# Two expert blocks of 16 token tiles instead of three, with the routing steps put in another order

### What is the reference?

```python
    h = _L0_tok_ref(x, ...)                       # patches -> mish gate * inner -> W3 + position code
    h = h + _L0_attn_ref(_layernorm(h), ...)
    h = h + _L0_ffn_ref(_layernorm(h), ...)

    # _L0_attn_ref, per sequence: the largest row norm sets the scale of the scores
    x_norm = jnp.sqrt(jnp.sum(x * x, axis=-1))
    bmax = jnp.max(x_norm, axis=1).reshape(b, 1, 1, 1)
    scale = 1.0 / (a * bmax + EPS)
    attn = jax.nn.softmax(ALPHA * score * scale, axis=-1)

    # _L0_ffn_ref, E = 32, TOP_K = 2
    sel = jax.nn.sigmoid(xt @ expert_sel.T)
    sel_val, sel_idx = jax.lax.top_k(sel, TOP_K)
    w = jnp.zeros((T, E)).at[jnp.arange(T)[:, None], sel_idx].add(sel_val)
    h = jax.nn.relu(jnp.einsum('td,edh->teh', xt, keys))
    out = jnp.einsum('teh,te,ehv->tv', h, w, values)
```

### Which lines change?

The groups form two blocks of four groups (16 tiles), which makes 16 + 16 = 32 chunks. The first sums are taken up after chunk 24 instead of 20. The routing step `d_route` is split into `d_slots` and `d_rows`, and in the loop the copy `d_bT` of the scaled rows (which the scores of the next group wait for) is called between them; the choice of the units moves behind both. The norms of the last sequences (`seq_norms(2)`, `t_bm(2)`, `seq_norms_out(2)`) spread over the iterations g = 3 and g = 4. The row that TensorE makes for the expert table moves behind the first scores of the next iteration. In the last part, the steps of groups 6 and 7 stand elsewhere among the chunks.

```diff
-    GB = (3, 3, 2)
+    GB = (4, 4)
-    COMBINE_AT = 20
+    COMBINE_AT = 24
...
ScalarE, last part
             store_chunk(0)
+            e_sel(G - 1)
             f_h(2)
             f_y(1)
-            e_sel(G - 1)
+            e_rstd2(G)
             f_xT(4)
             store_chunk(1)
-            e_rstd2(G)
...
+            f_h(4)
+            f_y(3)
             e_sel(G)
-            for n in range(4, CHUNKS):
+            f_xT(6)
+            store_chunk(3)
+            for n in range(5, CHUNKS):
...
VectorE
             def d_route(g):
 
+                d_slots(g)
+                d_rows(g)
+
+            def d_slots(g):
+
...
                 dve.tensor_tensor(prod[:, :, :, :], hot[:, :, ts, :],
...
+            def d_rows(g):
+
+                ts = slice(GT * g, GT * g + GT)
                 dve.wait_ge(S["route_read"], g + 1)
                 dve.tensor_reduce(posf[:, :, ts], prod[:, :, :, :], AX_X, ALU.add).then_inc(S["slot_sums"], 1)
...
+            gate_out(GROUPS - 2)
+            d_cc(0)
             gate_inner(GROUPS - 1)
-            d_cc(0)
-            gate_out(GROUPS - 2)
...
                     d_ln2_apply(g - 1)
+                if g == 4:
+                    seq_norms_out(2)
                 if nxt:
                     d_cx(g + 1)
...
                 d_o(g, 1)
-                if g == 3:
-                    seq_norms_out(2)
...
+                if g >= 2:
+                    d_slots(g - 2)
+                if nxt:
+                    d_bT(g + 1)
+                if g >= 2:
+                    d_rows(g - 2)
                 if g - 3 in LAST:
                     d_chosen(LAST.index(g - 3))
-                if g >= 2:
-                    d_route(g - 2)
-                if nxt:
-                    d_bT(g + 1)
...
             d_route(G - 2)
+            if G - 2 in LAST:
+                d_counts(LAST.index(G - 2))
             key_copy(2)
             key_copy(3)
             d_ln2(G)
+            key_copy(4)
+            d_ln2_apply(G)
             d_top(G - 1)
-            d_ln2_apply(G)
-            key_copy(4)
-            d_route(G - 1)
             key_copy(5)
...
             d_top(G)
+            key_copy(6)
+            d_route(G - 1)
+            key_copy(7)
...
             d_route(G)
-            key_copy(7)
+            key_copy(8)
             d_units(BLOCKS - 1)
...
-            key_copy(8)
+            key_copy(9)
+            key_copy(10)
             d_etab(BLOCKS - 1)
-            for n in range(9, CHUNKS):
+            for n in range(11, CHUNKS):
...
TensorE
             t_bt(0, 0)
             t_bt(0, 1)
-            embed(GROUPS - 2)          (moved up, before t_bt(0, 0))
...
                 t_s(g, 0)
+                if g - 4 in LAST:
+                    t_row(LAST.index(g - 4))
...
                     t_a2(g + 1)
+                    if g == 4:
+                        t_bm(2)
...
-                if g == 3:
-                    t_bm(2)
...
-                if g - 3 in LAST:
-                    t_row(LAST.index(g - 3))
...
             t_s(G, 0)
+            if G - 4 in LAST:
+                t_row(LAST.index(G - 4))
...
-            t_route(G - 1)             (moved from before f_m1(4) to behind f_m2(4))
...
-            t_route(G)                 (moved from before f_m1(6) to behind f_m2(5))
```

More of the change, by code:

```diff
@@ L1098, in _ @@
             d_ln2(G)
+            key_copy(4)
+            d_ln2_apply(G)
             d_top(G - 1)
-            d_ln2_apply(G)
-            key_copy(4)
-            d_route(G - 1)
             key_copy(5)
             if G - 2 in LAST:
-                d_units(LAST.index(G - 2))
+                d_begun(LAST.index(G - 2))
+                d_chosen(LAST.index(G - 2))
             d_top(G)
+            key_copy(6)
+            d_route(G - 1)
+            key_copy(7)
             if G - 2 in LAST:
                 d_etab(LAST.index(G - 2))
-            key_copy(6)
-            if G - 1 in LAST:
-                d_units(LAST.index(G - 1))
             d_route(G)
-            key_copy(7)
+            key_copy(8)
             d_units(BLOCKS - 1)
-            if G - 1 in LAST:
-                d_etab(LAST.index(G - 1))
-            key_copy(8)
+            key_copy(9)
+            key_copy(10)
             d_etab(BLOCKS - 1)
-            for n in range(9, CHUNKS):
+            for n in range(11, CHUNKS):
                 key_copy(n)
-                if n - 9 in range(BLOCKS):
-                    d_pos_y(n - 9)
+                if n - 11 in range(BLOCKS):
+                    d_pos_y(n - 11)
                 if n in combine_after:
@@ L1224, in t_bt @@
                 if g == 4:
+                    pe.wait_ge(S["bm_s"], 4 * 2 + 1)
+                if g == 5:
                     pe.wait_ge(S["bm_dve"], 3)
@@ L1369, in t_bm @@
                 pe.wait_ge(S["bm_s"], 4 * (i + 1))
+                if i == 2:
+                    pe.wait_ge(S["xT_copied"], NORM_GROUPS[i] + 1)
                 pe.transpose(banks[bank][:, c + P:c + P + n], seqmax_b[0:n, :], ident[0:n, 0:n])\
@@ L1389, in _ @@
             t_n2(1)
+            embed(GROUPS - 2)
             t_bt(0, 0)
             t_bt(0, 1)
-            embed(GROUPS - 2)
             for g in range(GROUPS - 1):
@@ L1494, in _ @@
             f_tp(3)
+            t_l(G - 1)
             f_m1(2)
             f_m2(1)
-            t_l(G - 1)
             f_tp(4)
@@ L1501, in _ @@
             t_x2(G)
-            t_route(G - 1)
             f_tp(5)
-            t_l(G)
             f_m1(4)
             f_m2(3)
-            if G - 2 in LAST:
-                t_row(LAST.index(G - 2))
+            t_l(G)
             f_tp(6)
@@ L1511, in _ @@
             f_m2(4)
+            t_route(G - 1)
+            if G - 2 in LAST:
+                t_row(LAST.index(G - 2))
             f_tp(7)
-            if G - 1 in LAST:
-                t_row(LAST.index(G - 1))
-            t_route(G)
             f_m1(6)
             f_m2(5)
+            t_route(G)
             f_tp(8)
@@ L1520, in _ @@
             f_m2(6)
+            f_tp(9)
+            f_m1(8)
+            f_m2(7)
             t_row(BLOCKS - 1)
-            for n in range(8, CHUNKS):
+            for n in range(9, CHUNKS):
                 if n + 1 < CHUNKS:
```

### What did one profiled run look like?

One profiled execution on the slowest core, in us unless ns is written; L12 is line 12 of the kernel. 1 busy time (PEld: TensorE's weight loads), 2 busy tenths in 40 slices (PEclk: granted clock), 3 DMA queues, 4 the chain that ended last, 5 costly groups with the idle time before them and its releaser, 6 DMA issues.

```text
span 299.8 us, 9332 instructions
## 1 busy us (share of the span) xinstructions
PE 249.4 (83%) x3173; PEld 212.6 (71%) x3173; DVE 194.3 (65%) x833; ACT 179.6 (60%) x379; POOL 150.8 (50%) x165
## 2 busy tenths in 40 slices
PE   7999997999999799989899799899999888850000
PEld 3455566888898688868799798799999877840000
DVE  3668898579797939898986777862354635532220
ACT  2379988777878467856545535667777665630000
POOL 5604420021127472747476477501777567777760
PEclk9999999999999879999999869999999999995555
DMA  6999996000001010104445457867999989873230
GB/s 162 347 386 401 331 297 185 2 3 2 4 10 57 21 55 11 58 18 129 120 130 155 145 147 233 258 185 206 268 267 269 279 231 271 244 215 101 61 104 10
DMA packets 69789, 47.81 MB, mean 159 GB/s; under 512 B 6384, under 2 KB 65392, under 8 KB 69488
## 3 DMA queue, kind: packets, MB, share of 16 engines
q1 hardware_dynamic: 44528, 28.35, 31.4%
q10 hardware_dynamic: 21120, 10.49, 12.0%
q0 software_dynamic: 4096, 8.40, 9.6%
HBM read 24.14 MB, written 23.07 MB: 157 GB/s over the span
## 4 chain that ended last, share of the span: by engine, by line
PE 60%; DVE 13%; issue 6%; POOL 5%; DMA 5%; ACT 5%; SPq 3%; POOLq 0%; DVEq 0%; ACTq 0%
PE bank L1453 10%; PE bank L1472 9%; PE bank L1139 9%; PE bank L1295 6%; POOL arena_a L369 5%; PE bank L1255 5%; PE bank L1441 4%; PE bank L1193 4%; PE bank L1157 2%; PE bank L1152 2%; PE bank L1269 2%; SPq L277 2%; DMA arena_a<-y_rows,pos_y 2%; DMA y_rows<-yb 2%; PE bank L1178 2%
## 5 line engine op out<-in xcount | busy, mean ns | idle before, releaser
L363 POOL DMA_INDIRECT xg_rows<-xn,pos_u x64 | 62.2, 972 | 49.0 <-DVE pos_u L944 31.9
L369 POOL DMA_INDIRECT arena_a<-y_rows,pos_y x64 | 60.8, 950 | 37.9 <-DMA y_rows<-yb 18.9
L1453 PE MATMUL bank<-arena_a,arena_b 128*128 128x128 f32 x320 | 44.1, 282 | 4.6 <-ACT arena_a L606 2.9
L1472 PE MATMUL bank<-values_sb,arena_b 128*128 x320 | 43.5, 280 | 0.9 <-ACT yb L620 0.9
L1453 PEld LDWEIGHTS bank<-arena_a,arena_b 128*128 128x128 f32 x320 | 39.7, 195 | 6.3 <-ACT arena_a L606 3.5
L1472 PEld LDWEIGHTS bank<-values_sb,arena_b 128*128 128x128 f32 x320 | 39.8, 195 | 1.2 <-issue 1.1
L1082 DVE SCALAR_TENSOR_TENSOR h<-arena_a,topw,h 128x128 f32<-128x128 f32 x32 | 11.3, 352 | 42.4 <-DMA arena_a<-y_rows,pos_y 42.4
L1001 DVE COPY arena_b<-keys_sb 128x128 f32 x160 | 26.9, 241 | 15.6 <-issue 9.2
L613 ACT ACTIVATE arena_b<-bank 128x512 f32<-128x512 f32 x40 | 23.9, 597 | 18.3 <-PE bank L1453 17.8
L329 POOL TENSOR_TENSOR rstd<-veps,mhalf 128x4 f32<-128x4 f32 x8 | 8.3, 1037 | 48.7 <-DVE veps L761 48.7
L620 ACT ACTIVATE yb<-bank 128x512 f32<-128x512 f32 x40 | 23.9, 597 | 14.1 <-PE bank L1472 13.2
(11 more groups left out here) (160 smaller groups left out, 472.8 us busy)
## 6 DMA issues: line engine op xcount, KB each, us to landing
arena_a<-xg_rows SPq DMA_DIRECT2D x160, 64.0 KB
y_rows<-yb ACTq DMA_DIRECT2D x40, 256.0 KB
xg_rows<-zeros SPq DMA_DIRECT2D x24, 256.0 KB, 4.0
arena_a<-patches_t SPq DMA_DIRECT2D x8, 512.0 KB, 9.0
keys_sb<-keys_t SPq DMA_DIRECT2D x1, 2048.0 KB, 13.3
values_sb<-values_t SPq DMA_DIRECT2D x1, 2048.0 KB, 17.6
tokens_out<-arena_a SPq DMA_DIRECT2D x7, 256.0 KB, 2.9
xg_rows<-xn,pos_u POOLq DMA_INDIRECT x64, 2.2
```

Source lines behind the costliest of these rows:

```text
L363: pool.indirect_dma_start(xg_dram[b], bass.IndirectOffsetOnAxis(ap=pos_u[:, k, t:t + 1], axis=0), xn[:, t, :], None).then_inc(S[f"scat{b}" ...
L369: pool.indirect_dma_start(yg[:, t % YR, k, :], None, y_dram[block_of(t)], bass.IndirectOffsetOnAxis(ap=pos_y[:, k, t:t + 1], axis=0))\
L1453: mm = pe.matmul(banks[HID_BANK][:, P * t:P * t + P], keyc[:, n % KR, t], xgT[:, n % 2, P * t:P * t + P], start=True, stop=True)
L1472: mm = pe.matmul(banks[Y_BANK][:, P * t:P * t + P], hexT[:, n % 2, P * t:P * t + P], values_sb[:, bass.ds(e, 1), :].rearrange("p a d -> p ...
```

### How fast was the old version?

| what | value |
|---|---|
| median of the runs | 302.37 us |
| the profiled execution's own time | 301.66 us |
| its span | 299.8 us |
| TensorE matmuls busy | 249.4 us (83%) |
| VectorE busy | 194.3 us (65%) |
| ScalarE busy | 179.6 us (60%) |
| GpSimd busy | 150.8 us (50%) |
| GpSimd's 64 scatters, L363 | 62.2 us, 972 ns each |
| GpSimd's 64 gathers, L369 | 60.8 us, 950 ns each |
| chain that ended last | TensorE 60%, VectorE 13%, issue 6%, GpSimd 5%, DMA 5%, ScalarE 5% |

### What was expected?

GpSimd's gathers were taken to set the end, so the first gather's start and the pauses count. The terms -3.15 + 4.45 - 4.7 + 4.0 - 3 gave -2.4 us, so 300.0 us, range 293.5 to 306.0.

### Faster or slower?

The edit cost 1.1% of the run time.

The changed kernel takes 305.54 us (median of 8 runs, 304.52 to 307.63) against 302.54 us for the kernel before: a ratio of 1.0106, 95% interval 1.0071 to 1.0141.

The account below looks back on a forecast made before the run.

Parts of the forecast that it names:

- That the gathers set the end, and the eight saved chunks are hidden: Kernel's end: GpSimd's gathers set it from 208.1 us; eight saved TensorE chunks, 2.2 us each, are mostly hidden under them.
- Two more chunks ahead of the first gather, +4.45 us against a pause of 3.15 us: Before the first gather: block 0 ends with chunk 15 instead of 13, +4.45 us; the pause between blocks goes, -3.15 us.
- The loop gains 4.7 us: Group loop: the scaled-row copy moves ahead of sums and offsets, and sequence norms leave the chain, -4.7 us together.
- the two steps named for it: Loop: copy ahead of 0.54 us of sums and offsets in five iterations, -2.7 us; 1.97 us norms step off the chain.
- The open load of chunk 0, +4.0 us: Start of the chunks: block 0's table is ready late, so chunk 0's load stands open before TensorE, +4.0 us.
- The last groups' steps fill better, -3 us: Last groups: the middle block's unit step vanishes and their steps fill the load wait better, -3 us, the weakest term.
- Block 1 should be stored in time: Border of the blocks: block 0 gathers for 40 us, 16 chunks take 36 us, so the pause goes, -3.15 us.
- The forecast's own way to the other side: TensorE idles at the late first load, loop gives nothing, first gather at 216: about 307 us; slower had chance 0.28.

### Why was the prediction wrong?

The forecast was 300.0 us and a gain; the kernel lost 3.0 us (305.54 against 302.54 us). The main cause is the two blocks, not the new order. Three blocks of 12, 12 and 8 tiles with the new order take 295.45 us, and two blocks of 16 tiles with the same order 305.54 us: a price of 10.1 us, which eats the 7.0 us that the new order gains over the kernel before. Two blocks in the old order take 305.58 us, so with two blocks the new order gains nothing.

- **That the gathers set the end, and the eight saved chunks are hidden: right.** TensorE worked 18 us less, its last chunk began 13.5 us sooner (249.77 against 263.25 us), and the kernel got slower: GpSimd's 64 gathers at 1.25 us apiece can start only when the first block is stored, and they started at 217.1 instead of 208.1 us. The terms of the sum put that start at 208.8 us.
- **Two more chunks ahead of the first gather, +4.45 us against a pause of 3.15 us: the mechanism right, the size short.** The sum had +1.3 us for both. With the two blocks alone, in the old order, the kernel took 305.58 us, +3.2 us. There chunk 15 followed chunk 13 by exactly 4.45 us, but the way from its product to the first gather took 2.2 us longer, and of the pause only 2.85 us could go, since 0.30 us stand between any two gathers.
- **The loop gains 4.7 us: the size right.** The copy that ends the last full iteration started 5.3 us sooner in the changed kernel. How much the two steps named for it gave (2.7 and 2.0 us) no run separates, and 1.2 us of the 5.3 are there with the two blocks alone.
- **The open load of chunk 0, +4.0 us: the mechanism right, the size too small.** TensorE stood 3.85 us at chunk 0, but then worked at half its clock until about 160 us: from the copy to chunk 0's first product it took 15.5 us instead of 8.25, +7.3 us. This consumes all that the loop had gained. With the attention taken out from behind this load the kernel took 303.75 us, a likely gain of 1.8 us.
- **The last groups' steps fill better, -3 us: about right in size, partly by luck.** Chunk 0 to chunk 14 took 4.4 us less. In the kernel before, TensorE waited 1.87 us in this stretch for normalised rows of VectorE and had a granted clock of 0.50 from 172 to 176 us; both are gone with the new order. The forecast named neither.
- **"Block 1 should be stored in time": the step that failed.** I compared 16 chunks at 2.2 us (36 us) with 32 gathers (40 us), but never asked when chunk 16 may begin. With two blocks, block 1 holds the very last groups, so its first load waits for the last scatter, issued at 198.46 us. The rows came at about 206 us, 4.5 us after TensorE wanted them, and since their transposes stand ahead of chunk 15's products, they held up block 0 as well: 7.35 instead of 2.2 us for this chunk. Behind that, block 1's chunks went at 2.58 us apiece instead of 2.2, so its last store was issued only at 254.7 us, and the 33rd gather, the first to read it, followed 3.45 us later. With chunk 15 finished ahead of chunk 16's transposes, the first gather came at 206.7 us, but a pause of 6.5 us opened before block 1, and the kernel took 305.83 us, as long as before: the hold-up alone is not the price, the late second block is. With group 6 routed sooner, the kernel took 302.44 us, 3.1 us less; by the traces the edit brought its scatters forward by 2 to 3 us.

The forecast's own way to the other side, with the first gather at 216 and 307 us, came near in both numbers, but only half of its reason held: TensorE did idle at the first load, while the loop did give its gain, and the late rows of block 1 took the place of the rest.

With chunk 15 finished first, group 6 routed sooner and the attention taken ahead of the first load together, the kernel took 301.41 us. The remaining 6 us to three blocks were not taken apart by a run of their own. By the traces, the first gather is 5.6 us behind that of three blocks. With three blocks and the new order, chunk 15 comes 5.4 us after chunk 13, which is where that kernel's first block ends; that the two extra chunks are what remains fits this, but was argued, not isolated.

On the way from the last scatter to TensorE, the chain of the changed kernel has 2.2 us from the scatter's issue to its landing. The Trainium skill ("DMA: Bandwidth & Descriptors", section "Anatomy of one DMA — SWDGE (gpsimd) path") gives about 2 us of fixed cost for a DMA issued by GpSimd; the trace agrees. To this come SyncE's own issues and the loads' landing: about 7.5 us from the last scatter's issue (198.46 us) to TensorE's first transpose (205.97 us).

### What carries over to other kernels?

When a serial stage at the end (here 64 gathers of 1.25 us) sets the time, cutting the work ahead of it gains nothing unless the stage starts sooner or pauses less; larger blocks save padding, but here they pushed back its start. When blocks are merged, ask of each block when its last input is there: three blocks had 14 more chunks ready behind the first block while the last groups were still being routed, and two blocks had none. A shorter loop pays only if the data for the next stage was ordered early enough, so check which event issues the first load and not only when the engine comes free; and change the size of blocks and the order of steps in separate runs, since here a gain of 7.0 us hid behind a loss of 10.1 us.

### What did the runs show of the hardware?

A wait for a load cost almost as much behind it as in itself. After 3.85 us of waiting, TensorE's granted clock was 0.50 until about 160 us. The 64 small products of the attention that came next took 3.63 us (2.06 us in the kernel before, at a granted clock of 1.00), with them the way from chunk 0's transposes to its product took 5.92 instead of 3.43 us, and the product itself took 0.86 us longer. In the execution with chunk 15 finished first, TensorE waited 2.69 us at the same place, and its granted clock was 0.73 from 150 to 155 us and 0.92 from 155 to 160 us. Nothing in the two kernels differs up to there: two executions of the same steps came out 2.6 us apart at the last scatter.

The chunks of block 1 also ran slower than TensorE could: 2.51 us apiece in the kernel with all three edits, against 2.22 us for the same step in the middle of the kernel before, with TensorE waiting now and then for loaded rows. The chain of waits of the changed kernel shows where that pace came from. From the landing of the last scatter at 200.7 us on it runs along SyncE, which issues the loads of chunks 16 to 28 one behind the other until 235.4 us: 2.4 us per chunk at its quickest, 2.7 us on average. Lines of that chain (start, length, what was waited for; SPq is SyncE, L277 issues a load):

```profile
198.46 2.23 DMA xg_rows<-xn,pos_u
200.75 0.62 SPq L271
201.55 0.33 SPq L277
...
235.39 4.54 DMA arena_a<-xg_rows
```

In the kernel before, the first load was issued 17.5 us before TensorE took up chunk 0. That a lead of the loads, or a quicker way to issue them, would give block 1 its 2.2 us per chunk back was not tested.
